# A two-layer metaformer block on eight cores: sums kept in one tensor, longer rings, outputs issued from two queues, and idle products between the matrix products

## The edit

The instructions of the computation stay the same, apart from the four `spread` products. What changes:

- `X2` and `X3` are gone: experts' sums, convolution, residual and the chosen pixels are all written into `X1` in place.
- The ring of gelu buffers has 10 places (4 before), that of weighted products 5 (3 before).
- `SPREAD` is 0: chunk 0's weights for experts 0 and 1 come by DMA like the others.
- The loads of `x`: SP issues both halves of chunk 0 first; ScalarE's queue issues only the second halves of chunks 1 to 3. The table `late` is loaded after chunk 5.
- `out` has two entries for a chunk: half 0 is issued by SP, half 1 by ScalarE's queue.
- 7 idle products at the start (8 before), and four `idle` stages of 3, 3, 9 and 4 such products (L886 of the changed kernel) in the first part.
- A new `STAGES` table: another order on every engine and other banks. Chunks run their experts in the order 1, 0 and 3, 2, then 5 and 4, 6, 7 (before: 0, 1, 2, 3, then 5, 4, 7, 6).
- `cen` waits for the `cen` before it.

The core of the diff (of the table only its first lines):

```diff
-SQ_RING, NT_RING, G_RING, TMP_RING = 2, 3, 4, 3
+SQ_RING, NT_RING, G_RING, TMP_RING = 2, 3, 10, 5
 BCW_RING = 2
-SPREAD = 2
+SPREAD = 0
+ACT_LOADS = [(1, 1), (1, 2), (1, 3)]
+LATE_TURN = 5
 GATE_ROWS = 32
-IDLE_FIRST = 8
+IDLE_FIRST = 7
...
-tc 1 0 @0; sq 1 0; vsum 1 0; rstd 1 0; tc 1 1 @1; tc 1 2 @2; tc 1 3 @3; sq 1 1; vsum 1 1; sq 1 2; tc 1 4 @4; mulT 1 0; vsum
+tc 1 0 @0; sq 1 0; vsum 1 0; tc 1 1 @1; sq 1 1; vsum 1 1; rstd 1 0; rstd 1 1; tc 1 2 @2; mulT 1 0; sq 1 2; vsum 1 2; rstd 1
+2; idle 0 3 @3; back 1 0 @0; tc 1 3 @3; sq 1 3; tc 1 5 @4; sq 1 5; mulT 1 1; back 1 1 @1; vsum 1 3; evac 1 1; vsum 1 5; tc 1
...
-            for k in range(QUARTERS):
-                sp.dma_start(chunk(X0, k)[HALF[0], :], in_dram(x, 0, k)).then_inc(s_x[k], 16)
-            sp.dma_start(K2[:, :], late).then_inc(s_late, 16)
-            for k in range(QUARTERS, CHUNKS):
+            for k in range(CHUNKS):
                 for i, h in enumerate(HALF):
-                    sp.dma_start(chunk(X0, k)[h, :], in_dram(x, i, k)).then_inc(s_x[k], 16)
+                    if (i, k) not in ACT_LOADS:
+                        sp.dma_start(chunk(X0, k)[h, :], in_dram(x, i, k)).then_inc(s_x[k], 16)
+                if k == LATE_TURN:
+                    sp.dma_start(K2[:, :], late).then_inc(s_late, 16)
...
-                elif name == "out":
-                    k, = piece
+                elif name == "out" and piece[1] == 0:
+                    k, i = piece
                     done(sp, "mspread", k)
-                    for i, h in enumerate(HALF):
-                        sp.dma_start(in_dram(out, i, k), chunk(X3, k)[h, :]).then_inc(s_out[k], 16)
+                    sp.dma_start(in_dram(out, i, k), chunk(X1, k)[HALF[i], :]).then_inc(s_out[k], 16)
...
-                    pool.tensor_tensor(chunk(X2, k), chunk(X2 if e else X1, k), TMP[:, slot(TMP_RING, "mulw", k, e), 0:COLS[k]],
+                    pool.tensor_tensor(chunk(X1, k), chunk(X1, k), TMP[:, slot(TMP_RING, "mulw", k, e), 0:COLS[k]],
...
+                elif name == "out" and piece[1] == 1:
+                    k, i = piece
+                    done(act, "mspread", k)
+                    act.dma_start(in_dram(out, i, k), chunk(X1, k)[HALF[i], :]).then_inc(s_out[k], 16)
...
+                elif name == "idle":
+
+                    _, many = piece
+                    turn(*stage)
+                    for _ in range(many):
+                        pe.matmul(bank(*stage)[:, 0:T], IDLE[:, 0:P], IDLE[:, :], start=True, stop=True)
```

More of the change, by code:

```diff
@@ L147 @@
-1 @7; gsum 0; gscale 2; csq 1; rstd 2 3; up 0 2 @0; gate 0; cz 1 @7; evac 2 1; gscale 3; down 0 0 @3; cmax 1; cw_rows 0 @6;
-mulT 2 3; cvec 1 @7; gelu 0 2; cneg 1; gmax 1; cw_read 0; up 0 7 @0; spread 1 @2; store 0; up 0 4 @6; gelu 0 1; cpow 1; down
-0 1 @4; spread 0 @5; gelu 0 7; cs 1; gfirst 1; spread_read 0; down 0 7 @0; gelu 0 4; cast 0 2; spread_read 1; down 0 2 @1;
-back 2 3 @5; mulw 0 0; up 0 3 @6; x1 5; gelu_table 0; mulw 0 1; evac 2 3; gelu 0 3; cast 0 1; up 1 0 @2; x1 7; x1 4; gelu 1
@@ L201 @@
-fdown 1 @3; count 0 6 @6; evac 4 6; rstd 4 7; mulT 4 7; evac 4 4; back 4 7 @7; ffn 1; wmul 1; rlog 1 0 @2; wadd 1; resid 6;
-evac 4 7; rlog 1 1 @7; decide 0 6; rlog_read 1 0; rlog_read 1 1; wstore 1; select 0 7; count 0 7 @3; fup 5 1 @5; decide 0 7;
-wcast 1; fup 6 1 @2; select 1 0; resid 3; hits 0; fgelu 5 1; count 1 0 @7; decide 1 0; select 1 1; fup 5 0 @4; ranks 0 @1;
-resid 7; count 1 1 @7; ffn 3; decide 1 1; fgelu 5 0; fup 6 0 @6; select 1 2; count 1 2 @0; decide 1 2; fgelu 6 0; select 1
-3; fdown 5 @4; count 1 3 @0; mask 0; ffn 5; fup 4 1 @5; fgelu 6 1; decide 1 3; wmul 3; mspread 0 @4; select 1 4; columns 1
@@ new lines @@
+back 3 0 @4; acc 2 4; tc 3 3 @7; mulw 2 7; acc 2 5; store 2; up 4 0 @0; acc 2 6; split 3 0; cen 3 3; gelu 4 0; up 5 3 @5; sq
+3 3; acc 2 7; up 4 3 @2; up 5 4 @0; low 3 0; vsum 3 3; gelu 5 3; rstd 3 3; gelu 4 3; gelu 5 4; tc 3 2 @4; cast 5 2; cen 3 2;
+cast 5 0; sq 3 2; mulT 3 3; vsum 3 2; conv 0 @5; rstd 3 2; up 5 1 @2; up 4 2 @0; gelu 5 1; conv_read 0; up 5 2 @6; up 5 0
+@2; gelu 4 2; down 4 1 @5; gelu 5 2; mulT 3 2; gelu 5 0; tc 4 0 @0; back 3 3 @1; cast 4 3; back 3 2 @4; down 5 1 @2; cast 4
@@ new lines @@
+0 2; sq 4 4; conv 5 @2; vsum 4 4; conv 6 @4; rstd 4 4; select 0 3; fgelu 1 1; fgelu 1 0; conv_read 5; mulT 4 4; conv 7 @5;
+tc 4 5 @2; conv_read 6; count 0 3 @4; conv_read 7; tc 4 6 @5; sq 4 5; tc 4 7 @3; back 4 4 @0; fdown 1 @1; vsum 4 5; sq 4 6;
+resid 2; vsum 4 6; sq 4 7; ffn 1; rstd 4 5; fdown 3 @6; rstd 4 6; decide 0 3; vsum 4 7; select 0 4; ffn 3; count 0 4 @1;
+mulT 4 5; mulT 4 6; back 4 5 @2; back 4 6 @7; rstd 4 7; resid 1; evac 4 5; evac 4 4; evac 4 6; fup 2 1 @5; wmul 1; decide 0
+4; resid 4; resid 6; mulT 4 7; back 4 7 @4; select 0 5; evac 4 7; count 0 5 @0; rlog 1 0 @7; rlog 1 1 @4; decide 0 5; fgelu
```

146 lines of the change are left out of this document (73 added, 73 removed).

## What the kernel has to compute

```python
x = x + _L0_conv_ref(_ln_c(x), L0_conv_W)          # a gate per image and channel
t = t + _L0_ffn_ref(_ln_t(t), ...)                 # mixture of experts
x = x + _L1_conv_ref(_ln_c(x), ...)                # four convolutions, weights +1 or -1
t = t + _L1_ffn_ref(_ln_t(t), ...)                 # only half of the pixels

# in _L0_ffn_ref: probs = softmax over 8 experts, cw = the two largest of them, else 0
def step(acc, params):
    w1, bb1, w2, bb2, we = params
    h = jax.nn.gelu(xf @ w1 + bb1, approximate=False)
    y = h @ w2 + bb2
    return (acc + we[:, None] * y, None)
```

## The kernel as it stood

| what | us |
|---|---|
| median of 3 runs | 220.69 |
| the profiled execution, its own time | 220.15 |
| span of its slowest core (core 1), first to last instruction | 218.4 |
| spans of the 8 cores | 213.5 to 218.4 |
| PE busy | 198.3 (91%) |
| DVE busy | 160.5 (74%) |
| POOL busy | 140.4 (64%) |
| ACT busy | 127.1 (58%) |

### One profiled run, no edit

The page is one execution under the profiler, slowest core; times in us unless marked ns, Lnnn a source line. Parts: engine busy times, 40 slices in busy tenths (PEclk is TensorE's granted clock), DMA queues, the critical chain, the costliest instruction groups (busy, mean ns, idle before and its releaser), DMA issues.

```text
span 218.4 us, 4372 instructions; the slowest of 8 cores (213.5 to 218.4 us)
## 1 busy us (share of the span) xinstructions
PE 198.3 (91%) x1378; PEld 106.9 (49%) x1378; DVE 160.5 (74%) x416; ACT 127.1 (58%) x217; POOL 140.4 (64%) x127
## 2 busy tenths in 40 slices
...
GB/s 107 260 229 3 0 3 3 108 21 25 182 249 235 166 53 145 112 230 206 87 68 201 30 101 72 0 87 0 0 9 144 3 0 3 36 118 0 54 105 139
DMA packets 13446, 19.61 MB, mean 90 GB/s; under 512 B 1760, under 2 KB 13168, under 8 KB 13424
## 3 DMA queue, kind: packets, MB, share of 16 engines
...
## 4 chain that ended last, share of the span: by engine, by line
PE 63%; DMA 13%; DVE 10%; SPq 4%; issue 3%; ACT 2%; POOL 1%; ACTq 0%; DVEq 0%
PE bank L814 17%; PE bank L822 13%; DMA weight_bcast<-cw_scratch 8%; PE bank L728 8%; PE bank L882 6%; PE bank L736 5%; PE bank L838 5%; SPq L500 4%; DMA cw_scratch<-cw_rows 3%; PE bank L866 2%; DMA x_in<-x 2%; DVE weighted L1074 2%; PE bank L726 2%; PE bank L850 1%; DVE norm_tok L969 1%
## 5 line engine op out<-in xcount | busy, mean ns | idle before, releaser
L548 POOL TENSOR_TENSOR x<-x,weighted 128x448 f32<-128x448 f32 (+1 forms) x64 | 65.0, 1030 | 28.5 <-DVE weighted L1074 26.1
L686 ACT ACTIVATE gelu<-bank,w_first 128x896 f32<-128x896 f32 (+1 forms) x64 | 56.3, 912 | 25.3 <-PE bank L814 17.1
L538 POOL TENSOR_TENSOR rstd<-var_sum,minus_half 112x8 f32<-112x8 f32 (+1 forms) x32 | 47.3, 1485 | 24.6 <-DVE var_sum L951 24.6
L814 PE MATMUL bank<-norm,w_first 64*128 64x448 f32 (+1 forms) x256 | 50.5, 515 | 1.3 <-DVE weighted L1074 1.1
L1074 DVE SCALAR_TENSOR_TENSOR weighted<-bank,w_first,weight_bcast 128x448 f32<-128x448 f32 (+1 forms) x64 | 38.2, 621 | 17.5 <-PE bank L822 10.3
L822 PE MATMUL bank<-gelu,w_more 128*64 128x448 f32 (+1 forms) x256 | 47.6, 502 | 2.6 <-DVE weighted L1074 2.6
L814 PEld LDWEIGHTS bank<-norm,w_first 64*128 64x128 f32 x256 | 21.9, 185 | 25.1 <-issue 23.7
L822 PEld LDWEIGHTS bank<-gelu,w_more 128*64 128x64 f32 x256 | 16.3, 136 | 28.0 <-issue 26.7
L951 DVE TENSOR_REDUCE var_sum<-square 112x8 f32<-112x520 f32 (+1 forms) x32 | 19.9, 623 | 12.2 <-ACT square L594 11.5
L594 ACT ACTIVATE square<-bank 112x512 f32<-112x512 f32 (+1 forms) x32 | 17.3, 545 | 16.6 <-PE bank L728 14.5
L969 DVE SCALAR_TENSOR_TENSOR norm_tok<-bank,rstd 112x512 f32<-112x512 f32 (+1 forms) x32 | 19.6, 619 | 2.8 <-POOL rstd L538 2.3
...
## 6 DMA issues: line engine op xcount, KB each, us to landing
...
weight_bcast<-cw_scratch SPq DMA_DIRECT2D x14, 112.0 KB, 4.2
...
out<-x SPq DMA_DIRECT2D x12, 112.0 KB, 2.3
x_in<-x SPq DMA_DIRECT2D x9, 112.0 KB, 4.6
...
x_in<-x ACTq DMA_DIRECT2D x3, 112.0 KB, 4.4
```

The source lines that it names most:

```text
L538: pool.tensor_tensor(tokens(RS, layer, k), tokens(VS, layer, k), HALF_NEG[0:TL, 0:groups(k)], ALU.pow).then_inc(s_rs, 1)
L548: pool.tensor_tensor(chunk(X2, k), chunk(X2 if e else X1, k), TMP[:, slot(TMP_RING, "mulw", k, e), 0:COLS[k]], ALU.add).then_inc(s_acc, 1)
L686: frees(act.activation(G[:, n % G_RING, :, 0:COLS[k]], PS[:, BANK[up]:BANK[up] + 2, 0:COLS[k]], func, bias=bias[:, e:e + 1]), *up)
L814: last = pe.matmul(PS[:, BANK[stage] + i, 0:COLS[k]], w[h, e, :], chunk(src, k)[h, :], start=True, stop=True)
```

## On the chip

Change in run time: -3.1%.

The changed kernel takes 214.25 us (median of 4 runs, 213.25 to 215.13), the kernel before on the same chip 221.12 us. The ratio is 0.9694, with a 95% interval of 0.9637 to 0.9752: 3.1% faster. On two later occasions the ratio was 0.9702 (0.9643 to 0.976) and 0.9745 (0.9684 to 0.9807).

The account below looks back on a forecast made before the run. TensorE was taken to bound the kernel, with output issuing on one queue holding the end. Terms -3.0 - 3.2 - 2.2 - 0.7 = -9.1 from 220.15 gave 211.05, predicted as 211.0 us, range 206.5 to 217.0.

Parts of the forecast that it names:

- the middle: Rings of ten and five, moved `down` stages: PE's gaps between 60 and 100 us go, -2.2 us, bounds 0 and -3.4.
- the first part: Start to weights of chunks 1 to 3: order -0.3, clock 0.4 of 3.2 us, together -0.7 us; bounds 0 and -3.6.
- the late stretch: Lower clock from 190.93 to 197.80 us: no drop expected after the change, -3.2 us, bounds 0 and -3.2.
- the first four and half of the last: Chances summed for faster: forecast 0.47, late drop stays 0.22, VectorE in the middle 0.12, more won 0.09, half of no-effect's 0.05.
- Three of its signs: Changed profile: PE's waits for weighted products under 1 us, `cw_rows` of chunks 1 to 3 near 48, PE's last product near 204.
- fewer products (`spread`): `spread`, 1.2 us of PE, goes where PE would wait for VectorE after the change: 0, at most -1.2 us.
- own time beyond the span: Sum made against the profiled execution's own 220.15 us, span 218.4 plus 1.75; no term for a change in this.
- Outputs on two queues: Kernel's end: four issues per queue for image 1, mask to end 6.4 us instead of 9.4, -3.0 us; bounds 0 and -3.8.
- the rival with 0.12: VectorE holds the middle, level with PE from 47 to 97 us; the ring gains nothing, 213.2 us, chance 0.12.
- the sign of being wrong: Prediction wrong if PE stands idle for more than 5 us between 50 and 180 us.
- the idle products at 0: First part: 19 new idle products stand where PE waits anyway, cost 0, with 7.5 us as the other end.
- The slower rival: Idle products stand in PE's path at the lower clock, all 7.5 us paid and late drop stays: 221.7 us, chance 0.05.

## Review

### Why the prediction was right, and where it was wrong

The direction, the size and the range held: 214.25 us (213.25 in the profiled execution) where 211.0 and 206.5 to 217.0 were said. The sum was 2.2 us too favourable, and one of its terms had the wrong sign. That it came so near is in part luck: the middle's miss of 3.4 us was made up by 2.3 us that the first part and the late stretch gave beyond their terms. (Of the chances, the first four and half of the last add up to 0.925, not 0.91.) Three of its signs missed: PE's waits for the weighted products are 2.7 us and not under 1, PE's last product on core 0 ends at 206.3 us and not near 204, and `cw_rows 1` starts at 45.7 us and not near 48. To split the difference I count the products that stand ahead of each milestone at their upper-clock durations (30.7, 84.7, 161.8 and 180.4 us ahead of `cw_rows 1`, `conv 0`, `rlog 1` and the last `mspread`s before; 28.9, 79.4, 157.0 and 178.9 after, idle products left out); what a stretch takes beyond its products is idle time, lower clock and idle products. These counts are estimates from the durations in the profiles. Core 1 before against core 0 after:

| term | predicted | measured | before, after |
|---|---|---|---|
| first part, to `cw_rows 1` | -0.7 | -2.3 | 19.0, 16.7 |
| middle, to `conv 0` | -2.2 | +1.2 | 3.3, 4.5 |
| `conv 0` to `rlog 1` | 0 | +0.5 | 0.4, 0.9 |
| late, to the last `mspread`s | -3.2 | -3.9 | 6.2, 2.3 |
| end | -3.0 | -2.2 | 8.1, 5.9 |
| fewer products (`spread`) | 0 | -0.6 | |
| own time beyond the span | 0 | +0.4 | 1.75, 2.15 |
| sum | -9.1 | -6.9 | |

One core of each kernel carries this table, and cores differ by about 1 us. By the medians of the milestone table the first part is -1.3 and the middle +0.8; with the two later executions of the changed kernel the first part is +0.1 and -0.9, the middle +0.4 and +0.5.

*Outputs on two queues: mechanism right, size 1 us too large.* SP and ScalarE issue 8 each, as said, and nothing else took the queue's place at first. But the tail from the mask took 7.0 us (7.84 on core 0) and not 6.4. Two things were left out of the chain. The first is the clock: on core 0 PE waits 1.15 us for `hits` and 0.85 us for the mask, its clock is at 0.50 from 203.0 us, and `fdown 7` takes 1.72 us. Cores 1, 2, 3 and 7 of the same execution have it at 0.93 to 0.97 us, and their tail is 6.83 to 6.92 us: the fall costs 1.0 us. The second is the waits between the engines: the parts named in the sum make 6.3 to 6.5 us by themselves, so 6.4 had nothing for them. Nor would a shorter chain have helped: with the chain cut in two variants the four outputs on each queue keep the tail at 6.8 to 7.1 us. The end of core 0 after:

```profile
206.01 0.45 ACT L697 ACTIVATE x_in<-bank,w_more 128x224 f32<-128x224 f32 x1 [2.83 <-PE bank L893]
206.01 2.95 ACTq L692 DMA_DIRECT2D out<-x  x3
...
207.27 0.65 POOL L568 TENSOR_TENSOR x_in<-x_in,x 128x224 f32<-128x224 f32 x1
208.02 0.41 DVE L1158 COPY_PREDICATED x<-bank,x_in 128x224 f32<-128x224 int32 x1 [0.99 <-POOL x_in L568]
```

The chain is the one predicted, `ffn 7`, `wmul 7`, `wadd 7`, `pick 7`. The rule of the Trainium skill that was weighed in the prediction ("Trainium Kernel Development and Optimization", Key Constraints: only issuing time is saved) is borne out by the size: by it and the DMA share at most 2.5 us was estimated, and 1.8 and 2.0 us were measured.

*The late stretch at the lower clock: right.* No core of the changed kernel has it between 180 and 200 us, in three executions. Its price can be read in the old order alone, from 190 to 200 us on core 0 and core 1 of the kernel before and on core 0 of the variant with longer rings:

```profile
190.00:200.00 10.00, 9.86 (x60) 4.42 (x60) 6.94 (x34) 4.95 (x13) 4.84 (x5) 0.83 0.18 44
```

```profile
190.00:200.00 10.00, 8.80 (x37) 4.12 (x38) 5.83 (x28) 3.68 (x5) 4.72 (x5) 0.66 0.34 82
```

```profile
190.00:200.00 10.00, 9.44 (x66) 4.81 (x68) 8.09 (x40) 5.32 (x14) 5.63 (x6) 1.00 0.31 73
```

They spend 3.4, 6.8 and 0 us at the lower level and take 100.79, 102.05 and 99.18 us from `conv 0` to the mask. So the whole stretch was worth 2.9 us where 3.2 were said, and the rest of the 3.9 us are waits that went with it, about 1.0 us: I had left these at 0 with a bound of -1.6.

*The middle: the step that failed.* The prediction took 2.2 us off for the longer rings, on the ground that VectorE had room. That the ring gains nothing since VectorE is the bound was the rival with 0.12, and it is what happened; more than that, the middle lost 1.2 us (0.4 to 0.8 by the medians). I had taken VectorE's 40.0 busy us in 50.0 as room. But in the new order the search for image 1's second expert stands as one block of 6.1 us (66.35 to 72.48 us) ahead of `mulw 0 2`, and PE has nothing left to do by then:

```profile
73.11 4.57 PE L827 MATMUL bank<-gelu,w_more 128*64 128x224 f32 x28 [1.59 <-DVE weighted L1086]
```

In the old order the same operations were slow too (core 1 of the kernel before):

```profile
72.52 1.24 DVE L1042 TENSOR_TENSOR gate_sel<-logits,gate_small 112x224 f32<-112x224 f32 x1
73.79 1.21 DVE L1043 TENSOR_TENSOR gate_sel<-gate_sel,const_late 112x224 f32<-112x224 f32 x1
...
75.89 0.39 DVE L1047 TENSOR_TENSOR gate_sel<-gate_sel 112x224 f32<-112x224 f32 x1
```

but its last part ran at 0.39 us each, and weighted products stood between its pieces (the sum of the exponentials, L1050, follows only at 78.95 us). A busy share of 80% says nothing of a block that somebody waits for. Taking 2.4 us out of that block brought some 1.3 us in the middle and took the 1.59 us wait away; the rings alone brought nothing. What made the rest of the gap to the -2.2 was not taken apart. PE's idle time between 50 and 180 us came to 4.56 us (busy 125.44 of 130.00), just inside the 5 us that the prediction had named as the sign of being wrong.

*The first part: mis-sized, for the wrong reason.* The order was put at -0.3 and the clock at -0.4, and the idle products at 0. Both sizes were off, and in opposite directions. Without the idle products the changed order has `cw_rows 1` at 48.1 and 48.2 us, which is 19.2 and 19.3 us beyond its 28.9 us of products, where the kernel before has 18.1 (48.8 less 30.7): the order alone costs about 1 us, with 10.2 us at the lower level on most cores in place of 6.8. The idle products give back about 2. The clock's term was too small: I counted 0.4 of 3.2 us since VectorE would hold that part, but VectorE in turn waits for PE's products there (7.02 us busy in place of 8.77 where the clock fell). The slower rival, idle products in PE's way, did not come: the 9 products ran from 20.93 to 22.81 us, and the `tc 2 0` behind them began at 22.91, with x1 as late as 22.41 us. The first stage took 1.33 us on this core, 0.73 us in another execution; what it cost is not shown.

```profile
10.40 1.33 PE L886 MATMUL bank<-idle_work 128*128 128x448 f16 x3
...
20.93 1.88 PE L886 MATMUL bank<-idle_work 128*128 128x448 f16 x9
22.91 0.69 PE L733 MATMUL bank<-const_early,x 128*112 128x128 f32 x4
```
